# Small cross-attention operations on ScalarE, w_q folded in by GpSimd, and fused weight products placed in the last attention tiles

**Profiler page.** The page is one execution under the profiler, slowest core; times in us unless marked ns, Lnnn a source line. Parts: engine busy times, 40 slices in busy tenths (PEclk is TensorE's granted clock), DMA queues, the critical chain, the costliest instruction groups (busy, mean ns, idle before and its releaser), DMA issues. The chain is left out here.

```text
span 1320.1 us, 44421 instructions
## 1 busy us (share of the span) xinstructions
PE 1270.8 (96%) x19156; PEld 1122.3 (85%) x19156; DVE 938.4 (71%) x2159; ACT 578.0 (44%) x1180; POOL 434.5 (33%) x419
## 2 busy tenths in 40 slices
PE   7899999999999999999999999996799999999995
PEld 5788888888888888888888888885799999999995
DVE  3566666666666666666666666684399999999997
ACT  3333323323233232332323323221588888888882
POOL 0121212111021110211102111010367777777785
PEclk9999999999999999999999999997799999999998
DMA  5001111110111101101011010111112222222211
GB/s 183 18 20 41 36 49 34 27 34 20 41 34 26 35 19 42 34 24 38 19 42 34 22 38 18 27 47 48 36 30 60 64 64 64 64 64 64 62 43 41
DMA packets 57513, 56.16 MB, mean 43 GB/s; under 512 B 9283, under 2 KB 51686, under 8 KB 57318
## 3 DMA queue, kind: packets, MB, share of 16 engines
q1 hardware_dynamic: 57046, 52.80, 13.8%
q10 hardware_dynamic: 272, 0.52, 0.1%
HBM read 36.51 MB, written 16.78 MB: 40 GB/s over the span
## 5 line engine op out<-in xcount | busy, mean ns | idle before, releaser
L645 POOL TENSOR_TENSOR prob<-prob,rowinv 128x512 f32<-128x512 f32 x64 | 67.4, 1054 | 476.9 <-DVE rowinv L528 476.9
L283 PE MATMUL proj_ps<-xT_hi,w_hi 128*128 128x512 f32 x512 | 208.4, 407 | 10.9 <-DVE w_lo L563 9.5
L535 DVE STREAM_TRANSPOSE probT<-prob 32x512 f32<-32x512 f32 x256 | 180.0, 703 | 40.3 <-POOL prob L645 37.7
L283 PE MATMUL proj_ps<-xT_hi,w_lo 128*128 128x512 f32 x512 | 201.1, 393 | 0.0
L283 PE MATMUL proj_ps<-xT_lo,w_hi 128*128 128x512 f32 x512 | 200.3, 391 | 0.0
L347 PE MATMUL o_ps<-wo_hi,vecT_hi 128*128 128x256 f32 x512 | 144.7, 283 | 5.9 <-DVE vecT_lo L584 5.9
L347 PE MATMUL o_ps<-wo_hi,vecT_lo 128*128 128x256 f32 x512 | 144.4, 282 | 0.0
L347 PE MATMUL o_ps<-wo_lo,vecT_hi 128*128 128x256 f32 x512 | 144.2, 282 | 0.0
L436 ACT ACTIVATE prob<-prob 128x512 f32<-128x512 f32 x64 | 40.4, 632 | 222.9 <-DVE prob L519 222.9
L514 DVE TENSOR_REDUCE rowmax<-score_ps 128x16 f32<-128x512 f32 x64 | 44.3, 692 | 110.5 <-PE score_ps L316 110.4
L283 PEld LDWEIGHTS proj_ps<-xT_hi,w_hi 128*128 128x128 f32 x512 | 96.6, 189 | 30.4 <-issue 11.7
(11 more groups left out here) (161 smaller groups left out, 3340.8 us busy)
## 6 DMA issues: line engine op xcount, KB each, us to landing
x_cols<-in_xT_dram SPq DMA_DIRECT2D x16, 512.0 KB, 4.1
x_res<-in_x_rows_dram SPq DMA_DIRECT2D x64, 128.0 KB, 2.1
y_rows<-y_nat SPq DMA_DIRECT2D x256, 32.0 KB, 1.6
c_nat<-y_rows SPq DMA_DIRECT2D x32, 256.0 KB, 2.7
out_dram<-y SPq DMA_DIRECT2D x64, 128.0 KB, 1.8
cqT<-in_ctxT_dram SPq DMA_DIRECT2D x32, 77.0 KB, 2.5
q_nat<-in_ctx_dram SPq DMA_DIRECT2D x32, 77.0 KB
qT<-in_L_attn_Wkv_dram SPq DMA_DIRECT2D x2, 512.0 KB, 8.3
```

Of the source, the lines that this page charges most:

```text
L283: ins = pe.matmul(dst[:], w[:, j, k, cols], t[:, k, :], start=(m == 0), stop=(m == 5))
L535: ins = dve.transpose(probT[b * L:(b + 1) * L, :, (b % 2) * L:(b % 2 + 1) * L], prob[b * L:(b + 1) * L, :, :])
L645: pool.tensor_tensor(prob[:], prob[:], rowinv[:].unsqueeze(2).broadcast_to([P, NH, L]), ALU.mult).then_inc(prob_done, 1)
```

**Old kernel.**

| | before |
|---|---|
| time, median of 3 | 1320.03 us (1319.99 to 1321.85) |
| profiled execution, its own time | 1322.01 us |
| its span in the profile | 1320.1 us |
| PE busy | 1270.8 us (96%) |
| DVE busy | 938.4 us (71%) |
| ACT busy | 578.0 us (44%) |
| POOL busy | 434.5 us (33%) |

**Task.**

```python
# cross attention
s = (c @ w_c + b_c)[:, :, None] + (q @ w_q + b_q)[:, None, :] + einsum('bcd,bqd,d->bcq', c, q, w_cq) + b_cq
a = softmax(s, axis=2)
b_att = softmax(max(s, axis=2), axis=1)
...
# tree
gate = sigmoid((x @ Wq.T) @ routers.T)
ret = leaf_prob(gate) @ leaf_values
return ret @ Wout_w.T + Wout_b
# every layer norm
(x - mean) / sqrt(var + 1e-5)
```

**Modification.**

- The score bank is opened by one product of a matrix of ones and `q_sum`, which GpSimd makes three batches ahead (`weigh_q`), and no more by two products with `wq_rows`.
- `veps` (variance plus epsilon) of both norms and `smax` are computed by ScalarE.
- The gate's fused product stands behind `context` of the last tile but one, the leaves' two halves ahead of `context` and of `project_out` of the last tile; their rounding moves accordingly.

```diff
@@ TensorE, first block
+                def fuse_gate():
+                    pe.wait_ge(big_in, NBIG)
+                    emptied(0)
+                    ... the same four products into proj_ps[0]
+                def fuse_leaves(k):
+                    if k == 0:
+                        pe.wait_ge(small_in, NSMALL)
+                        pe.wait_ge(leaf_sd_done, 2)
+                        emptied(1)
+                    ... the same products of half k into proj_ps[1]; the bias with k == 0
                     if T >= TAIL:
                         project_v(T + 1, 0)
                         project_v(T + 1, 1)
                         scores(T + 1)
                         project_out(T - 1)
+                        if T == NT - 1:
+                            fuse_leaves(0)
                         context(T)
+                        if T == NT - 2:
+                            fuse_gate()
                         continue
...
+                fuse_leaves(1)
                 project_out(NT - 1)
-                fuse()
@@ ScalarE, first block
                         exp(T + 1)
+                        if T == NT - 1:
+                            act.wait_ge(fused, 1)
+                            act.activation(gate_hi, proj_ps[0][:], ACT.Copy).then_inc(fused_hi, 1)
                         context_hi(T)
...
-                act.wait_ge(fused, 1)
-                act.activation(gate_hi, ...)
-                act.wait_ge(fused, 2)
+                act.wait_ge(fused, 3)
                 act.activation(leafw_hi, ...)
@@ VectorE, first block
                         norm_out(T - 1)
+                        if T == NT - 1:
+                            dve.wait_ge(fused_hi, 1)
+                            dve.tensor_tensor(gate_lo, proj_ps[0][:], gate_hi, ALU.subtract)
                         context_lo(T)
...
-                norm(NT - 1)
-                norm_out(NT - 1)
-                dve.wait_ge(fused_hi, 1)
-                dve.tensor_tensor(gate_lo, ...)
                 dve.wait_ge(fused_hi, 2)
                 dve.scalar_tensor_tensor(leafw_lo, ...)
+                norm(NT - 1)
+                norm_out(NT - 1)
@@ TensorE, second block, scores(t)
-                    for k in range(KT):
-                        pe.matmul(s_ps, cst["wq_rows"][:, k, :], qT[t % 2][:, k, :].unsqueeze(1).broadcast_to([P, CT, NQ]),
-                                  start=(k == 0), stop=False)
+                    after(pe, wq_q_done, t)
+                    pe.matmul(s_ps, cst["ones"][:], q_sum[:].unsqueeze(1).broadcast_to([P, CT, NQ]), start=True, stop=False)
@@ ScalarE, second block, in the order of a step
                         act.activation(we_r[(t + 1) % 2][0][:], we32[:], ACT.Copy).then_inc(we_hi_done, 1)
+                    if live(t):
+                        act.wait_ge(z_mean_done, t + 1)
+                        after(act, z_rstd_done, t - 1)
+                        act.activation(veps[0][:], mv[0][:, :, 1], ACT.Identity, bias=cst["eps"][:]).then_inc(z_var_done, 1)
...                  the two tanh, then y2
+                    if live(t - 3):
+                        after(act, r3_mean_done, t - 3)
+                        after(act, r3_rstd_done, t - 4)
+                        act.activation(veps[1][:], mv[1 + (t - 3) % 2][:, :, 1], ACT.Identity, bias=cst["eps"][:])\
+                            .then_inc(r3_var_done, 1)
                     if live(t + 2):
                         after(act, neg_smax_done, t + 2)
                         after(act, turned_done, t + 1)
+                        act.activation(smax[:], neg_smax[:], ACT.Identity, scale=-1.0, bias=const[:]).then_inc(smax_done, 1)
@@ VectorE, second block
-                    dve.tensor_scalar(smax[:], neg_smax[:], -1.0, const[:], ALU.mult, ALU.add).then_inc(smax_done, 1)
-                        dve.tensor_scalar(veps[0][:], mv[0][:, :, 1], EPS, None, ALU.add).then_inc(z_var_done, 1)
-                        dve.tensor_scalar(veps[1][:], mv[n][:, :, 1], EPS, None, ALU.add).then_inc(r3_var_done, 1)
@@ GpSimd, second block
+                def weigh_q(t):
+                    pool.wait_ge(qT_in[t % 2], 16 * (t // 2 + 1))
+                    after(pool, scores_done, t - 1)
+                    pool.tensor_tensor(q_scaled[:], qT[t % 2][:], vec3[:, 2, :].unsqueeze(2).broadcast_to([P, KT, NQ]),
+                                       ALU.mult).then_inc(q_scaled_done, 1)
+                    after(pool, q_scaled_done, t)
+                    pool.tensor_tensor(q_sum[:], q_scaled[:, 0, :], q_scaled[:, 1, :], ALU.add).then_inc(wq_q_done, 1)
+                weigh_q(0)
                 for t in STEPS:
...                  c_lo, we, rstd[0], w_lo, we_lo
+                    if live(t + 3):
+                        weigh_q(t + 3)
...                  rstd[1], y3
```

More of the change, by code:

```diff
@@ L98, in decoder_layer @@
         cst["const"] = sb("const", [P, 1])
-        cst["wq_rows"] = sb("wq_rows", [P, KT, P])
+        cst["eps"] = sb("eps", [P, 1])
         cst["ones"] = sb("ones", [P, P])
@@ L349, in project_out, with emptied @@
                     ins.then_inc(o_done, 1)
-                def fuse():
+                def emptied(n):
+                    pe.wait_ge(evac[n], evacs(max(m for m in PLACES if bank_of(m) == n)))
+                def fuse_gate():
                     pe.wait_ge(big_in, NBIG)
[L353 to L357, removed]
+                    emptied(0)
                     for k in range(KT):
@@ L362, in fuse @@
                     ins.then_inc(fused, 1)
[L363 to L371, removed]
+                def fuse_leaves(k):
[3 more added lines that the diff above has]
+                        emptied(1)
+                    dst = proj_ps[1][:, k * D:(k + 1) * D]
+                    for e in range(KT):
+                        ins = pe.matmul(dst, leaf_sd[:, k, e, :], raw["wout"][:, e, :], start=(e == 0),
+                                        stop=(k == 1 and e == KT - 1))
+                    if k == 0:
+                        for half in range(2):
+                            ins = pe.matmul(dst, cst["ones"][0:1, :], cst["bias_raw"][0:1, 1, :], start=False,
+                                            stop=(half == 1))
                     ins.then_inc(fused, 1)
@@ L469, in _ @@
                         exp(T + 1)
+                        if T == NT - 1:
+                            act.wait_ge(fused, 1)
+                            act.activation(cst["gate_hi"][:].rearrange("p k e -> p (k e)"), proj_ps[0][:], ACT.Copy)\
+                                .then_inc(fused_hi, 1)
                         context_hi(T)
@@ L486, in _ @@
                     qk_out(q + 3)
-                act.wait_ge(fused, 1)
-                act.activation(cst["gate_hi"][:].rearrange("p k e -> p (k e)"), proj_ps[0][:], ACT.Copy)\
-                    .then_inc(fused_hi, 1)
-                act.wait_ge(fused, 2)
+                act.wait_ge(fused, 3)
                 act.activation(cst["leafw_hi"][:].rearrange("p k e -> p (k e)"), proj_ps[1][:], ACT.Copy,
@@ L597, in _ @@
                         norm_out(T - 1)
+                        if T == NT - 1:
+                            dve.wait_ge(fused_hi, 1)
+                            dve.tensor_tensor(cst["gate_lo"][:].rearrange("p k e -> p (k e)"), proj_ps[0][:],
+                                              f(cst["gate_hi"][:]).rearrange("p k e -> p (k e)"), ALU.subtract)
                         context_lo(T)
@@ L612, in _ @@
                     qk_out(q + 3)
-                norm(NT - 1)
-                norm_out(NT - 1)
-                dve.wait_ge(fused_hi, 1)
-                dve.tensor_tensor(cst["gate_lo"][:].rearrange("p k e -> p (k e)"), proj_ps[0][:],
-                                  f(cst["gate_hi"][:]).rearrange("p k e -> p (k e)"), ALU.subtract)
                 dve.wait_ge(fused_hi, 2)
@@ L648, in cross_constants @@
                 def cross_constants():
+                    chain(pool.memset(cst["eps"][:], EPS))
                     pool.wait_ge(small_in, NSMALL)
@@ L652, in cross_constants @@
                         chain(pool.tensor_tensor(part, part, ident[:], ALU.add))
-                    for k in range(KT):
-                        chain(pool.tensor_scalar(cst["wq_rows"][:, k, :], cst["ones"][:], cst["vec3"][:, 2, k:k + 1], None,
-                                                 ALU.mult))
                     chain(pool.tensor_tensor(cst["const"][:], cst["consts"][:, 0:1], cst["consts"][:, 1:2], ALU.add))
@@ L716, in cross_and_tree @@
         g_mat = sb("g_mat", [P, KT, NQ])
+        q_scaled = sb("q_scaled", [P, KT, NQ])
+        q_sum = sb("q_sum", [P, NQ])
         c_nat = [sb(f"c_nat{u}", [P, CT, D]) for u in range(2)]
@@ L775, in cross_and_tree @@
         z_done = [sem(f"z_done{ct}") for ct in range(CT)]
+        q_scaled_done, wq_q_done = sem("q_scaled_done"), sem("wq_q_done")
         z_stats_done, z_mean_done, z_var_done = sem("z_stats_done"), sem("z_mean_done"), sem("z_var_done")
```

(10 more changed lines are left out.)

**Effect.** The kernel now needs 1.7% more time.

The kernel became slower: 1343.56 us, median of five (1343.41 to 1344.56), against 1320.03 us, now also of five (1319.99 to 1322.28); the ratio of the means is 1.0173, 95% interval 1.0162 to 1.0185. The profiled execution's span is 1341.8 us against 1320.1.

A forecast was written before the change was run, and what follows sets the result against it. TensorE, busy 11.37 us of a step's 11.37, was taken to set the cross stage's time. 1320 - 8.3 (scores product) + 1 (GpSimd's near tie) - 1.5 (stage boundary) = 1311.2 us; predicted 1311, range 1306 to 1317.

The forecast's parts named there:

- That TensorE sets the time in the cross stage: Cross stage: TensorE is busy 11.37 us of a step of 11.37, VectorE 10.60, ScalarE 9.34, GpSimd 9.06.
- The term of 8.3 us: Score bank's opening in the cross stage: one fp32 product instead of two saves about 0.26 us a step, 32 times.
- That GpSimd pays: Cross stage: power 0.8 us later, weighing about 1.0; GpSimd's loop 11.1 us beside TensorE's 11.1, about 1 us of loss.
- The strongest way to the other side: Cross stage: GpSimd's loop reaches 11.7 us, TensorE waits 0.3 a step, kernel near 1327 us; chance of slower 0.06.
- That taking three small operations from VectorE buys nothing directly: Cross stage: VectorE, busy 10.60 us of a step of 11.37, does not set the time, so relieving it gains nothing directly.
- The boundary between the stages: Before the second block: fused products leave the end, `cqT` loads 2 us earlier, the first leaf product costs part; 1.5 us gained.

**Why the prediction was wrong.**

It forecast 1311 us, the measured time is 1343.56, beyond the range and on the other side.

**The main cause.** The addition of epsilon for the first cross norm was moved from VectorE to ScalarE and put behind the rounding of `we`. That alone, in the kernel before, took it from 1321.2 to 1344.5 us; taken back alone, it left the changed kernel at 1316.2; and moved up by one place on ScalarE it left it at 1321.3. GpSimd raises that sum to the power -1/2, then makes `w_lo`, a subtraction of 128x512 elements; VectorE makes `shift` of the power, and ScalarE then makes `y2`, which empties the PSUM banks of `z`. After the change the power starts 0.93 us after `we` (the GpSimd operation before it) instead of 0.1. With it `w_lo` is 0.8 us later, and the shift, which becomes ready just as `w_lo` starts, is held until that ends (1.24 us instead of 0.15). `y2` comes 0.8 us later, and TensorE waits for it about 1 us a step, 32 times; the step grows from 11.37 to 12.12 us.

It takes both, the late power and the hold, to delay `y2`. With the power as late but the shift not held (mean and variance in PSUM) the shift ended 3.10 us after `we` had begun, against 3.44 before and 4.23 after the change, though that kernel still took 1326.3 us, as another VectorE operation was then held in its place; with the power back in time the shift was still held, for 0.60 us, and ended at 3.36. In the kernel before, too, the shift ended with `w_lo`, as VectorE came to it only then.

**That TensorE sets the time in the cross stage.** This is the step that failed first. TensorE was busy all of the 11.37 us of a step and did not wait, so I took 0.26 us less work (one scores product instead of two) for 0.26 us less time. But a loop of dependences ran beside it that was just as long: `z`, mean, epsilon, power, shift, `y2`, next `z`. ScalarE's reading of the `z` bank ended at 1156.00 and TensorE took the bank up at 1156.10. With GpSimd's weighing of the query and the single product alone, TensorE waited 0.21 us of its 0.26, and the step went only from 11.37 to 11.35 us. The term of 8.3 us was worth about 0.6 by itself.

**That GpSimd pays.** I did see that the power would start later (0.8 us forecast; from its start, measured against that of `we`, 1.39 before and 2.23 after), and entered it only as load in GpSimd's own loop, with 1 us of loss in all. There it was harmless: GpSimd still waited 1.4 us a step for its input `w4q` from ScalarE. The weighing took 0.44 and 0.32 us, together 0.76, where 1.0 was forecast. What I didn't do was follow the power to what waits for it. The strongest way to the other side that I named was an overloaded GpSimd, near 1327 us, and this was the wrong one; no run supports it.

**That taking three small operations from VectorE buys nothing directly.** It nearly held: two of the three, moved with the weighing, gave, with the first epsilon left on VectorE, a step of 11.29 us, against 11.37 before and 11.35 with the weighing alone.

**The boundary between the stages, 1.5 us forecast.** 3.2 us came, as the second block starts at 913.74 instead of 916.93. The fused products that now fill TensorE's waits there do their part, but how much isn't settled. TensorE's granted clock between 898 and 910 us was 1.00, the level of 2.4 GHz, in all five traces with the fused products moved, and their second blocks started at 912.93 to 913.74. It was 0.72, 0.91 and 1.00 in the three without, with starts at 916.93, 914.82 and 914.21. So at an equal clock the move may be worth only some 0.5 to 1.3 us, my estimate from these starts. No run moved the fused products alone.

**The hold of the shift.** The Trainium skill states it in "SBUF — State Buffer", section "Who interferes with whom": a VectorE instruction with two SBUF inputs contends with a GpSimd instruction that reads SBUF, over a pair of ports that the first to start keeps for the whole instruction. The traces agree: the shift took 1.24 us with both operands in SBUF, 0.16 with one of them in PSUM, beside the same `w_lo`. That the section counts `tensor_scalar` among the operations that can contend agrees with `q`, 0.23 us alone and 1.37 beside `c_lo`. That the first to start keeps the ports does not come out of that case: the record of `q` starts 0.06 us ahead of that of `c_lo` (1156.73 and 1156.79), and still `q` is the one that is held. Such lengths stood in the profile of before as well: `smax`, a `tensor_scalar` of 128x2 elements, took 0.83 us there from 1155.30 and ended with GpSimd's `we_lo`, which ran from 1154.82 for 1.29 us.

**What to carry to other kernels.**

An engine at 100% may still stand beside a dependence loop of the same length: before counting work taken from it, follow each buffer that it reopens back through its chain, and read how long before its use it came free (here at most 0.1 us). An operation of 0.3 us on an idle engine costs what stands ahead of it in that engine's list, plus what its later result collides with; here neither did harm without the other. Where a tiny VectorE operation on a critical chain is much longer than its size asks, look at what GpSimd runs at that moment; freeing one such operation can hand the hold on to the next.

**What the runs showed of the hardware.**

- A 128x2 operation of VectorE with both operands in SBUF took 0.15 us alone and up to 1.25 us when it became ready just after a 128x512 operation of GpSimd had begun: it ended 0.02 us after that operation. With one operand in PSUM it took 0.16 us beside the same operation.
- Where the hold falls depends on phase: with the shift freed by a wait on GpSimd, `q`, another 128x2 operation of VectorE, went from 0.23 to 1.37 us on average beside `c_lo`, a 128x512 subtraction of GpSimd; the step grew from 12.12 to 12.28 us, and the kernel gained only 3.5 us (1343.56 to 1340.05), in its first steps.
- An operation of 128x2 elements took ScalarE 0.28 us, and its consumer on GpSimd started 0.36 us after it had started.
